# Routing affinities from the transposed residual sum, one root for two norms, and block 2's routing moved into the attention loop

**Trace summary.** One profiled execution on the slowest core, in us unless ns is written; L12 is line 12 of the kernel. 1 busy time (PEld: TensorE's weight loads), 2 busy tenths in 40 slices (PEclk: granted clock), 3 DMA queues, 4 the chain that ended last, 5 costly groups with the idle time before them and its releaser, 6 DMA issues.

```text
span 323.5 us, 7469 instructions
## 1 busy us (share of the span) xinstructions
PE 281.4 (87%) x2798; PEld 235.4 (73%) x2798; DVE 234.1 (72%) x654; ACT 228.3 (71%) x430; POOL 97.0 (30%) x136
## 2 busy tenths in 40 slices
PE   7789899999999999989999999987787209999970
PEld 6568678888888878868777887766566209999970
DVE  0869976677879896877988787775736614899981
ACT  3499877888888787878878779874354205988860
POOL 5022211311134221152523115224033310355453
PEclk9999999999999999999999999998978557999995
DMA  6669999940000000000000000000000034566610
GB/s 201 193 174 354 296 267 272 274 97 0 2 2 2 0 2 3 1 19 10 8 2 2 1 2 27 0 11 2 0 18 19 17 129 151 172 204 203 207 38 1
DMA packets 31719, 27.37 MB, mean 85 GB/s; under 512 B 1771, under 2 KB 25270, under 8 KB 31684
## 3 DMA queue, kind: packets, MB, share of 16 engines
q1 hardware_dynamic: 30306, 24.72, 27.7%
q0 software_dynamic: 1248, 2.14, 2.0%
q10 hardware_dynamic: 130, 0.04, 0.1%
HBM read 9.46 MB, written 11.78 MB: 66 GB/s over the span
## 4 chain that ended last, share of the span: by engine, by line
PE 52%; DVE 18%; ACT 12%; issue 7%; POOL 5%; DMA 3%; SPq 2%; POOLq 0%; DVEq 0%; ACTq 0%
PE ps_scores L1227 6%; DVE p_lo L650 6%; PE ps_scores L1020 5%; PE ps_work L967 4%; ACT p_hi L475 4%; PE ps_work L962 4%; PE ps_work L968 3%; PE ps_scores L1014 3%; PE ps_work L969 3%; PE ps_scores L1238 3%; ACT probs L468 3%; PE ps_proj L1238 3%; PE ps_ctx L1049 2%; DMA slots<-pay,slot_i 2%; PE ps_ctx L1051 2%
## 5 line engine op out<-in xcount | busy, mean ns | idle before, releaser
L405 POOL TENSOR_SCALAR_AFFINE_SELECT probs<-probs 128x512 f32<-128x512 f32 x64 | 44.4, 716 | 113.8 <-ACT probs L468 113.7
L650 DVE TENSOR_TENSOR p_lo<-probs,p_hi 128x1024 f16<-128x1024 f32 x64 | 58.7, 959 | 9.8 <-ACT p_hi L475 9.7
L468 ACT ACTIVATE probs<-ps_scores,log_factor 128x1024 f32<-128x1024 f32 x64 | 54.2, 900 | 14.4 <-PE ps_scores L1014 14.3
L475 ACT CAST p_hi<-probs 128x1024 f16<-128x1024 f32 x64 | 50.2, 837 | 5.8 <-POOL probs L405 5.8
L1020 PE MATMUL ps_scores<-w2T 64*128 64x256 f32 x256 | 50.2, 389 | 0.0
L1049 PEld LDWEIGHTS ps_ctx<-v_hi,p_hi 128*128 128x128 f16 x384 | 34.9, 98 | 14.5 <-DVE p_lo L650 7.0
L1014 PEld LDWEIGHTS ps_scores<-w2T 64*128 64x128 f32 x256 | 35.5, 186 | 13.2 <-issue 11.7
L1049 PE MATMUL ps_ctx<-v_hi,p_hi 128*128 128x65 f16 x384 | 38.9, 196 | 5.1 <-DVE p_lo L650 4.0
L453 ACT ACTIVATE w2T<-ps_work,small 128x512 f32<-128x512 f32 x64 | 40.8, 696 | 2.9 <-PE ps_work L969 2.8
L1014 PE MATMUL ps_scores<-w2T 64*128 64x128 f32 x256 | 42.0, 284 | 0.0
L573 ACT ACTIVATE w2n<-ps_scores,w1n 128x128 f32<-128x128 f32 x92 | 26.3, 368 | 22.3 <-PE ps_scores L1227 21.9
(11 more groups left out here) (179 smaller groups left out, 660.1 us busy)
## 6 DMA issues: line engine op xcount, KB each, us to landing
slots<-fill SPq DMA_DIRECT2D x4, 2244.0 KB, 21.4
w1n<-wb SPq DMA_DIRECT2D x23, 259.0 KB
w2n<-in_L_ffn_w_dram SPq DMA_DIRECT2D x1, 2048.0 KB, 15.1
w2n<-slots SPq DMA_DIRECT2D x23, 66.0 KB, 2.0
x_all<-in_L_attn_states_dram SPq DMA_DIRECT2D x1, 768.0 KB, 9.1
wb<-in_L_attn_Wq_dram SPq DMA_DIRECT2D x2, 256.0 KB, 4.4
wb<-in_L_attn_Wk_dram SPq DMA_DIRECT2D x2, 256.0 KB, 4.7
wb<-in_L_attn_Wv_dram SPq DMA_DIRECT2D x2, 256.0 KB, 5.1
```

The source lines that it names most:

```text
L405: pool.affine_select(out=v, in_=v, compare_op=ALU.is_ge, fill=0.0, base=0, pattern=[[0, 4], [1, P]], channel_multiplier=-1).then_inc(probs ...
L468: act.activation(probs[:, g % 2, cols], ps[:, cols], ACT.Exp, scale=DH ** -0.5, bias=log_factor[:]).then_inc(exp_done, 1)
L475: act.copy(p_hi[:, g % 2, cols], probs[:, g % 2, cols]).then_inc(p_hi_ready, 1)
L650: dve.tensor_tensor(p_lo[:, g % 2, cols], probs[:, g % 2, cols], p_hi[:, g % 2, cols], ALU.subtract).then_inc(probs_ready, 1)
```

**Old kernel.**

- time, median of 3: 326.24 us (326.11 to 328.62)
- profiled execution, its own time: 325.65 us
- its span in the profile: 323.5 us
- TensorE, VectorE, ScalarE, GpSimd busy: 87%, 72%, 71%, 30%
- chain that ended last: TensorE 52%, VectorE 18%, ScalarE 12%, issue 7%, GpSimd 5%, DMA 3%
- mean granted TensorE clock: 0.941 of full speed

**Reference program.**

```python
# attention, x: [8, 256, 128]
q, k, v = tanh(x @ W + bias), in 16 heads of 64 each
a = tanh(softmax(causal(q @ k.T / 8)) @ v @ Wo + bo)
x1 = (y - mean(y)) / sqrt(var(y) + 1e-5)              # y = x + a

# experts, for each token of x1
aff = x1 @ centroids.T                                # 8 numbers
e = argmax(aff); alpha = sigmoid(aff[e])
h = (x1 - mean(x1)) * rsqrt(var(x1) + 1e-5) * ln_g[e] + ln_b[e]
ye = x1 + relu(h @ w1[e].T + b1[e]) @ w2[e].T + b2[e]
out = layernorm(x1 + alpha * ye + (1 - alpha) * x1)
```

**Modification.** The affinities are no longer taken from the transposed x1 but from the transposed sum: GpSimd adds the two stored parts of the transposed input into yT and, later, the transposed attention output (for the last block VectorE adds the latter). The product of the row mean with the sum of each centroid is subtracted from them, and the factor of the first norm, which is positive and does not move the maximum, is applied to the largest one before the sigmoid. The inner norm's variance is computed from the first one as v/(v+eps), its mean is left out, and one power on GpSimd gives both factors. The turning of x1, its copies and the second statistics are gone. Affinities, choice, ranks and scatters of each block move earlier, so block 2 is placed in the last group of the body. Behind the body the order of the weight transposes against block 3's routing changes. Declarations are left out below.

```diff
...
         plan += [("v", m) for m in value_units(k) if m < groups]
-    return plan + [("ctxT", groups - 2), ("aff", last - 1), ("rank", last - 1), ("ctxT", groups - 1), ("attn", last),
-                   ("x1T", last), ("aff", last), ("rank", last), ("count", 0)]
+    return plan + [("ctxT", groups - 2), ("ctxT", groups - 1), ("attn", last),
+                   ("aff", last), ("rank", last), ("count", 0)]
...
 def slot_plan(blocks):

-    plan = {}
+    plan = {3: [("csum", 0, None)]}
     for b in range(blocks):
         for h in range(2):
             if b >= 1:
                 plan.setdefault(8 * (b - 1) + 1 + h, []).append(("xT", b, h))
             plan.setdefault(8 * (b + 1) + 3 + h, []).append(("attn", b, h))
-            plan.setdefault(8 * (b + 1) + 6 + h, []).append(("x1T", b, h))
-        plan.setdefault(8 * (b + 2), []).append(("aff", b, None))
-        plan.setdefault(8 * (b + 2) + 1, []).append(("rank", b, None))
+        plan.setdefault(8 * (b + 1) + 5, []).append(("aff", b, None))
+        plan.setdefault(8 * (b + 1) + 7, []).append(("rank", b, None))
     return {k: v for k, v in plan.items() if k < 8 * blocks}
...
-            def root(b, inner):
-
-                pool.wait_ge(var_ready, 2 * b + inner + 1)
-                pool.tensor_tensor(pay[:, :, RSTD:RSTD + 1] if inner else rstd[:], var_eps[:], minus_half[:],
-                                   ALU.pow).then_inc(rstd_ready, 1)
+            def root(b):
+
+                pool.wait_ge(var_ready, b + 1)
+                pool.tensor_tensor(roots[:], squares[:], minus_half[:], ALU.pow).then_inc(rstd_ready, 1)
+
+            def sum_xT(b):
+
+                wait(pool, aff_taken, b)
+                pool.wait_ge(xT_split, 2 * (b + 1))
+                pool.tensor_tensor(yT[:], xT_hi[:, b % 2, :].bitcast(F32), xT_lo[:, b % 2, :].bitcast(F32),
+                                   ALU.add).then_inc(xsum_ready, 1)
+
+            def add_attn(b):
+
+                pool.wait_ge(xsum_ready, b + 1)
+                pool.wait_ge(proj_drained, b + 1)
+                pool.tensor_tensor(yT[:], yT[:], aT[:], ALU.add).then_inc(yT_ready, 1)
...
                 pool.wait_ge(slot_ready, b + 1)
+                pool.wait_ge(pay_ready, b + 1)
...
             for k in range(GROUPS):
                 i, s = k % 8, k // 8
                 mask(k, k % 2)
+                if i == 6:
+                    sum_xT(s)
+                if s >= 1 and i == 3:
+                    add_attn(s - 1)
                 if s >= 1 and i == 4:
-                    root(s - 1, 0)
-                if s >= 1 and i == 5:
-                    root(s - 1, 1)
-                if s >= 2 and 1 <= i <= 4:
-                    scatter(s - 2, i - 1)
+                    root(s - 1)
+                if s >= 2 and i < BLOCK_TILES:
+                    scatter(s - 2, i)
             for t in range(BLOCK_TILES):
                 scatter(BLOCKS - 2, t)
-            root(BLOCKS - 1, 0)
-            root(BLOCKS - 1, 1)
+            root(BLOCKS - 1)
             for t in range(BLOCK_TILES):
                 scatter(BLOCKS - 1, t)
...
                 act.wait_ge(top_ready, blk + 1)
-                act.activation(exp_neg[:], top[:, :, 0:1], ACT.Exp, scale=-1.0).then_inc(expneg_ready, 1)
+                act.activation(exp_neg[:], gate[:], ACT.Exp, scale=-1.0).then_inc(expneg_ready, 1)
...
-                if s >= 2 and i == 1:
-                    exp_gate(s - 2)
+                if s >= 1 and i == 6:
+                    exp_gate(s - 1)
...
-            exp_gate(BLOCKS - 2)
             high_ctx(GROUPS - 1)
...
             for n in range(5):
                 drain_turned(n)
             tanh_out(BLOCKS - 1)
-            for n in range(5, 11):
-                drain_turned(n)
-            copy_x1T(BLOCKS - 1)
-            for n in range(11, 16):
+            for n in range(5, 14):
                 drain_turned(n)
             exp_gate(BLOCKS - 1)
+            for n in range(14, 16):
+                drain_turned(n)
...
+                wait(dve, xsum_ready, blk - 1)
...
-                dve.tensor_scalar(var_eps[:], mv[:, :, 1:2], EPS, None, ALU.add).then_inc(var_ready, 1)
+                var = mv[:, :, 1:2]
+                link(dve.tensor_scalar(squares[:, 0], var, EPS, None, ALU.add))
+                dve.reciprocal(rvar[:], squares[:, 0])
+                link(dve.scalar_tensor_tensor(out=inner[:], in0=squares[:, 0], scalar=EPS, in1=var, op0=ALU.mult,
+                                              op1=ALU.add))
+                dve.tensor_tensor(squares[:, 1], inner[:], rvar[:], ALU.mult).then_inc(var_ready, 1)
+                link(dve.tensor_tensor(mean_part[:], mv[:, :, 0:1].broadcast_to([P, BLOCK_TILES, E]),
+                                       csum[:].unsqueeze(1).broadcast_to([P, BLOCK_TILES, E]), ALU.mult))
...
-                dve.wait_ge(rstd_ready, 2 * blk + 1)
+                dve.wait_ge(rstd_ready, blk + 1)

                 wait(dve, scattered, 16 * BLOCK_TILES * blk)
                 for t in range(BLOCK_TILES):
-                    last = dve.tensor_scalar(pay[:, t, 0:D], y[:, t, :], mv[:, t, 0:1], rstd[:, t, :],
-                                             ALU.subtract, ALU.mult)
-                last.then_inc(x1_ready, 1)
...
-            def inner_stats(blk):
-
-                dve.wait_ge(x1_ready, blk + 1)
-                for t in range(BLOCK_TILES):
-                    last = dve.bn_stats(stats[:, t, :], pay[:, t, 0:D])
-                link(last)
-                for t in range(BLOCK_TILES):
-                    last = dve.bn_aggr(mv[:, t, :], stats[:, t, :])
-                link(last)
-                dve.tensor_copy(pay[:, :, MEAN:MEAN + 1], mv[:, :, 0:1])
-                dve.tensor_scalar(var_eps[:], mv[:, :, 1:2], EPS, None, ALU.add).then_inc(var_ready, 1)
...
+                    dve.tensor_scalar(pay[:, t, 0:D], y[:, t, :], mv[:, t, 0:1], roots[:, 0, t, :],
+                                      ALU.subtract, ALU.mult)
+                dve.tensor_copy(pay[:, :, RSTD:RSTD + 1], roots[:, 1])
...
+            def subtract_mean(src):
+
+                link(dve.tensor_tensor(aff[:], src.rearrange("p (t e) -> p t e", e=E), mean_part[:], ALU.subtract))
...
-                link(dve.tensor_copy(aff[:].rearrange("p t e -> p (t e)"), beside_aff))
+                subtract_mean(beside_aff)
                 dve.sem_inc(beside_drained, 1)
+                dve.sem_inc(aff_taken, 1)
...
-                last.then_inc(top_ready, 1)
-                dve.wait_ge(top_ready, blk + 1)
+                link(last)
...
+            def scale_gate(blk):
+
+                dve.wait_ge(rstd_ready, blk + 1)
+                dve.tensor_tensor(gate[:], top[:, :, 0:1], roots[:, 0], ALU.mult).then_inc(top_ready, 1)
...
             def place(blk):

-                dve.wait_ge(rstd_ready, 2 * blk + 2)
                 dve.wait_ge(expneg_ready, blk + 1)
                 link(dve.tensor_scalar(exp_one[:], exp_neg[:], 1.0, None, ALU.add))
                 dve.reciprocal(pay[:, :, ALPHA:ALPHA + 1], exp_one[:])
-                dve.tensor_copy(pay[:].bitcast(I32)[:, :, TOKEN:TOKEN + 1], token_f[:])
+                dve.tensor_copy(pay[:].bitcast(I32)[:, :, TOKEN:TOKEN + 1], token_f[:]).then_inc(pay_ready, 1)
+                dve.tensor_scalar(token_f[:], token_f[:], float(BLOCK), None, ALU.add)
+
+            def place_slots(blk):
+
                 link(dve.tensor_tensor(slot8c[:], slot8[:], chosen[:], ALU.mult))
                 link(dve.tensor_reduce(slot_f[:], slot8c[:], AX.X, ALU.add))
                 dve.tensor_copy(slot_i[:].unsqueeze(2), slot_f[:]).then_inc(slot_ready, 1)
-                dve.tensor_scalar(token_f[:], token_f[:], float(BLOCK), None, ALU.add)
...
                 if s >= 1 and i == 5:
-                    inner_stats(s - 1)
-                if s >= 2 and i == 0:
-                    choose(s - 2)
-                if s >= 2 and i == 1:
-                    place(s - 2)
+                    choose(s - 1)
+                    scale_gate(s - 1)
+                if s >= 1 and i == 7:
+                    place(s - 1)
+                    place_slots(s - 1)
             normalise(GROUPS - 1)
-            take_aff(BLOCKS - 2)
-            choose(BLOCKS - 2)
             low_ctx(GROUPS - 2)
-            take_ranks(BLOCKS - 2)
             low_ctx(GROUPS - 1)
-            place(BLOCKS - 2)
...
+            dve.wait_ge(xsum_ready, BLOCKS)
+            dve.wait_ge(proj_drained, BLOCKS)
+            dve.tensor_tensor(yT[:], yT[:], aT[:], ALU.add).then_inc(yT_ready, 1)
             residual_1(BLOCKS - 1)
-            layer_norm_1(BLOCKS - 1)
-            inner_stats(BLOCKS - 1)
             take_aff(BLOCKS - 1)
             choose(BLOCKS - 1)
+            layer_norm_1(BLOCKS - 1)
+            scale_gate(BLOCKS - 1)
             take_ranks(BLOCKS - 1)
+            place_slots(BLOCKS - 1)
             place(BLOCKS - 1)
...
```

(95 more changed lines are left out.)

**Outcome.** Faster: a run takes 3.3% less time than it did.

The changed kernel takes 317.28 us (median; 314.69 to 320.42) against 327.03 us for the kernel before, timed beside it: a ratio of 0.9672, 95% interval 0.9612 to 0.9732, or 10.7 us. The ratio leaves out the 320.42 us, an execution in the chip's slower state, so it is not the ratio of the two medians. The profiled execution took 314.69 us, the shortest of the four, and its granted clock is the highest of them (0.967; the others have 0.960, 0.954 and 0.954); its span is 313.0 us. TensorE is busy for 87% of it as before, GpSimd for 34% (30% before), and the mean granted clock before was 0.941.

The account below looks back on a forecast made before the run. TensorE nearly always busy to about 231 us, then waits in the body's last four groups and a serial routing chain before the expert stage. 3 + 1.6 + 2.3 = 6.9 us, 326.2 to 319.3; range 315.5 to 322.8.

Parts of the forecast that it names:

- Block 3's routing: Tail behind the body: sum to affinities falls from 7.8 to about 4.2 us, part given back; count 2.3 us sooner (1.7 to 3.5).
- The choice of block 2 off VectorE: First part of the tail: choosing block 2 no longer holds VectorE ahead of the next output projection's low part; 1.6 us gone.
- The body: Groups before the tail: scatter issued a group earlier, one root, second statistics and turned-back x1 gone; 3 us, of up to 4.
- The named way to end slower: GpSimd's two 128x512 sums take several us each, delaying masks of two groups per block: 328 us; slower by over 1%: 0.03.

**Why the prediction was right.**

The prediction put 319.3 us with a range of 315.5 to 322.8; the kernel took 317.28, against 327.03 before. The main cause is the one it named for the tail: the routing behind the body is a serial chain, and the change takes steps out of it, of which those ahead of block 3's affinities are worth 4.2 us. Block 3's affinities no longer wait for statistics, root, norm, turning and copy of x1, and block 2 is placed inside the body. With block 3's affinities put back behind its norm the kernel took 322.4 us, and in the trace the affinities came 4.2 us later with TensorE still at full clock up to them. With block 2's choice and placing put back behind the body it took 319.65 us, not quite clear of the spread; of the 2.3 us that its trace lost up to block 3's sum, some 1.5 were TensorE's clock. By the ratios to the kernel before the two losses are 6.2 and 3.4 us of the 10.7 gained; no run put both back at once.

The total lies 2 us below the forecast and within its range. That the body's term came near in size is luck, since it came for other reasons than the one given, and some of the gain is TensorE's clock, which the prediction had not counted.

Point by point, against the profiled spans:

- **Block 3's routing, 2.3 us: it was 5.2.** This is the term that was mis-sized. The step from the sum to the affinities was to fall from 7.8 to about 4.2 us and fell to 3.45; the transposed sum also begins 0.8 us behind the tanh, where the sum y stood 1.4 us behind it. But then some 1.3 us were to be given back, because six sets of weight transposes stand ahead of the ranks, 5.6 us at the rate read from the kernel before, and the gate's exponential behind one more. Those transposes had been read at 1.2 GHz. In the changed kernel TensorE holds 2.4 GHz there, the 24 transposes end 3.0 us after they begin, TensorE waits 0.69 us for the choice, and nothing is given back.
- **The choice of block 2 off VectorE, 1.6 us: the stretch gave 3.2.** The first output projection behind the body comes 1.65 us sooner against the body's end, as said. Nearly all of the other 1.5 us is TensorE's clock: eight weight transposes took 1.87 us before and 1.12 after, the last projection 1.63 and 0.94.
- **The body, 3 us: it was 2.4, and mostly not for the reason given.** It was to come from an earlier scatter and a second root that no longer stands ahead of a mask. The 2.61 us read for the scatter are its flight in the chain; VectorE's idle time for it was 1.72. With the scatters alone put back one group the kernel took 317.49 us, the same, though in its one trace, of an execution of 321.6 us, VectorE waited 4.05 us for the scatter. What the traces show instead: up to group 29 TensorE had 2.2 us less to do, the turning of x1 among it; group 29 lost 2.0 us; then 1.1 us came where the kernel before had the scatter and the second root in its chain, and 1.3 us where TensorE did the contexts and the turning of group 30 at 2.4 GHz and not at 1.2. None of these was tried by itself. The new price is that one group of each block (13, 21, 29) takes 8.3 us for 6.3 before. In group 13, 1.1 us of it is TensorE's work, nearly all affinity matmuls that stood in a later group before, and 0.8 us TensorE's waits, which end with or just behind work of VectorE; VectorE has four more small operations there, and its low parts take longer beside GpSimd's root and mask.
- **The named way to end slower**, that GpSimd's two sums take several us each and hold up the masks, did not come: each takes 1.28 us. Their cost is another one, VectorE's operations beside them.
- **What was missed.** The chain of waits before showed block 2's four scatters, 2.28 us of flight and then block 3's norm in one row: the norm could not start before 245.3 us, however soon y and its root were ready (the root ended at 245.27, so both chains met there). Keeping TensorE at full clock with extra matmuls, in the kernel before, gave 330 us, and in its trace the norm waited 3.65 us for those scatters. The change both sends these scatters sooner and takes the norm off the way to the affinities.

What stays open is the price of the clock by itself: the extra matmuls that held it stood in the chain too. An estimate from rows at either clock is 3.5 us of the 10.5 between the profiled spans: 1.2 for the contexts and the turning of group 30 (3.18 us before, and 1.97 in the kernel before with the clock held), 1.4 for the eight transposes and the last projection, 0.9 for block 3's affinity matmuls (1.87 us before, 0.96 after). How much of that the change earned, and how much is this execution's own, is not shown: it was the fastest of the four and had the highest granted clock, and the other three left no trace.

**What to carry to other kernels.**

A rate read from a stretch at half clock is no price for the same work elsewhere: look at the granted clock of the stretch before taking a mean from it, and work out the term at both levels. When a serial tail decides, ask for each step not only how long it takes but which other chain ends at the same point; here two of them ended within 0.1 us, and only a change to both could pay. A flight that the chain of waits shows is not yet a gain of that length: look at how long the engine stood idle for it and at what else ends there, and at more than one execution, since here the same scatter took from 2.6 to 4.6 us to land. And when work moves to another group, count it there before calling the longer group a stall.

**What the hardware showed that was not expected.**

A small operation of VectorE can take six times as long beside GpSimd. In the changed kernel the comparison that makes `chosen` from two operands in SBUF took 1.18 us beside the sum on GpSimd, and 0.19 where GpSimd was idle; VectorE's line, then GpSimd's:

```profile
112.17 1.18 DVE L766 TENSOR_TENSOR chosen<-expert_ids,top_f 128x32 bf16<-128x32 f32 x1
```

```profile
112.02 1.28 POOL L425 TENSOR_TENSOR yT<-xT_hi,xT_lo 128x512 f32<-128x512 f32 x1
```

It ends just behind GpSimd's operation, so it seems to have stood still for all of it. The Trainium skill, on the page SBUF — State Buffer, section Who interferes with whom, says that a VectorE instruction with two inputs in SBUF contends with a GpSimd instruction that reads SBUF; this trace agrees, 1.18 us for 0.19.

The power on GpSimd takes 1.04 us for four numbers in each partition and 1.67 us for eight, so the one root for two norms is longer on the path than the first of two was.

In the kernel before, TensorE's clock fell behind waits of 1.98, 1.25 and 1.81 us from 223 us on, and the next work took up to nearly twice as long (eight affinity matmuls 1.87 us for 0.96). But the changed kernel has waits of 1.70 and 1.25 us in the same places and its clock did not fall in the profiled execution, so the length of the wait just ahead does not tell it. The Trainium skill, on the page TensorE: Matmul & The Clock Gate, section What's actually happening, calls the half rate the default that activity releases; the stretches at 0.50 behind waits agree with it.
